# Mixture-of-experts rows gathered by token lists, results added to the output in memory

## The chip, the cores and the metric

The kernel runs on one core of a Trainium2 chip. The metric is the device time of one execution in microseconds (us). The engines are TensorE (PE, its weight loads apart as PEld), VectorE (DVE), ScalarE (ACT), GpSimd (POOL) and SyncE (SP). SP and POOL issue nearly all DMAs, each on a queue of its own: SP on a hardware queue (q1 in the page), POOL on the software queue (q0).

## The reference

A cross-attention block and a mixture of experts, on 8 x 224 = 1792 tokens of width 512:

```python
x = x + L0_xattn_ref(_layernorm(x), ctx_768, ...)        # 16 heads, low-rank additions, 750 context rows
x = x + L0_ffn_ref(_layernorm(x), w_gate, c_fc, c_proj)

# L0_ffn_ref, 8 experts, each token goes to the 2 best
scores = softmax(xf @ w_gate);  weights, idx = top_k(scores, 2)
h = exp_x[e] @ c_fc[e]                  # 512 -> 1536
h = silu(h[:, :768]) * h[:, 768:]
exp_out = h @ c_proj[e]                 # 768 -> 512
out[token] = sum over its 2 experts of weight * exp_out
```

For the inputs given, the experts get 356, 312, 542, 548, 597, 422, 369 and 438 rows, so 3, 3, 5, 5, 5, 4, 3 and 4 steps of 128 rows, 32 in all.

## The kernel before

The program is five blocks, one after the other. Every block has one instruction stream per engine, in the order in which it is written, with semaphores between them; the end of a block waits for all engines. To keep float32 precision, every operand of a large matmul is split into a high part (rounded to the fast format, a copy on ScalarE) and a low part (what is left, a subtraction), and each product is done in three passes.

- `prepare` and `attend`: the weights and the attention of the 8 batches. In each batch SP also writes zeros over a part of `slots_scratch` (`clear_slots`, L986).
- `project` (from L425): for each batch b, two tiles T of 112 tokens. The output projection is `multiply` (L778, 24 matmuls a tile), the residual `residual` (L648, L650), the layer norm `norm` (L657 to L665), then `turn` (L787), `gate` (L796), `choose` (L673 to L690, the two best experts), `rank` (L804, L805, how many earlier tokens went to each expert) and `place` (L698 to L706, the row of each token in `slots_scratch`). POOL then scatters the normed rows there (L573, two indirect DMAs a tile). TensorE's order in batch b is multiply(2b), rank(b-2), turn(b-1), multiply(2b+1), gate(b-1). The attention output of batch b+1 comes in by L510 and is split by ScalarE (`high`, L595) and VectorE (`low`, L640). The weights of expert 0 are split here, one piece a batch (L612, L710).
- `experts` (from L1415): loops over the steps g. SP loads 128 rows of `slots_scratch` (L1500); TensorE turns them (L1626), does the first product (L1650, 36 matmuls) and, one step late, the second (L1638, 18 matmuls); the result `y` goes back to `slots_scratch` (L1504). POOL splits the weights of the next expert alone (L1537 high, L1539 low, 7 pieces of 128x1536) and reloads their buffer `stage` as soon as a part of it is free (L1543). In a step the order on TensorE is: first product of g, turn of the rows of g+1 (`turn_x`), second product of g-1, turn of the activations.
- `combine` (from L1663): each token's two rows are gathered from `slots_scratch` (L1700, 32 indirect DMAs), weighted and added to the residual (L1709, L1712), and stored.

Of the kernel before, what the change touches and what calls it, by code (L numbers as in the profile page):

```python
# [59 lines left out]
MINSTEPS = 2  # L60
# [5 lines left out]
ROOM = E * KMAX + 3  # L66
# [4 lines left out]
ZEROS = [ROOM * b // B for b in range(B + 1)]  # L71
# [352 lines left out]

def project(nc, dram, const):  # L425

    ident, logits, top, stage, pos, table, w1, w2 = (const[k] for k in ("ident", "logits", "top", "stage", "pos", "table", "w1_0", "w2_0"))
    o_loaded, o_high, o_low, out_stored, w1_loaded = (const[k] for k in ("o_loaded", "o_high", "o_low", "out_stored", "w1_loaded"))
    view = late_views(const)
    wo, o_hl, xn, xnT = (view["wo_h"], view["wo_l"]), (view["o_h"], view["o_l"]), view["xn"], view["xnT"]  # L430
    with ExitStack() as ctx:
# [21 lines left out]
        iota = sb("iota_e", [TQ, E])  # L453
        thr = sb("thresholds", [1, KMAX])
# [9 lines left out]
        picked = sb("picked", [TQ, 2, QT, E])  # L464
        posf = sb("posf", [TQ, 2, QT])
# [35 lines left out]
        pos_ready = sem("pos_ready")  # L501
        scattered = [sem(f"scattered{i}") for i in range(XNS)]
# [5 lines left out]
        def _(sp):  # L508
# [16 lines left out]
            for b in range(B):  # L525
# [4 lines left out]
                sp.dma_start(dram["x2"][b], xr[b % XRS]).then_inc(x2_stored[b % XRS], 16)  # L530
                if b >= 1 and b - 1 + XRS < B:
                    sp.wait_ge(xn_done, b * QT)
                    sp.wait_ge(x2_stored[(b - 1) % XRS], 16 * ((b - 1) // XRS + 1))
                    load_x(b - 1 + XRS)
            sp.wait_ge(w0_split, PIECES)
            for dst, src in expert_weights(dram, stage, 1):
                sp.dma_start(dst, src).then_inc(w1_loaded, 16)
            for i in range(XRS):
                sp.wait_ge(x2_stored[i], 16 * len(range(i, B, XRS)))
            for i in range(XNS):  # L540
                sp.wait_ge(scattered[i], 32 * len(range(i, NT, XNS)))

        @block.gpsimd
        def _(pool):
# [4 lines left out]
            nc.gpsimd.memset(ahead[:, :, 0], 0.0).then_inc(const_set, 1)  # L549
            for e in range(E):  # L550
# [17 lines left out]
            def scatter(g):  # L568

                pool.wait_ge(pos_ready, g + 1)  # L570
# [16 lines left out]
        def _(act):  # L587
# [21 lines left out]

            def weights_high(c):  # L610
# [1182 lines left out]
```

## Time and profile before

| | |
|---|---|
| median of 3 runs | 1832.6 us (1827.64 to 1834.66) |
| the profiled execution | 1828.23 us, its span 1826.6 us |
| mean granted clock of TensorE | 0.951 |
| PE busy, PEld busy | 1652.2 us (90%), 1473.5 us (81%) |
| DVE, ACT, POOL busy | 1024.5, 789.6, 652.4 us |
| software queue q0 | 10944 packets, 43.05 MB |
| hardware queue q1 | 109440 packets, 110.89 MB |

The page's slices show three stretches: attention up to about 1145 us with PE full, `project` up to about 1314 us with PE at 8 tenths and less, `experts` up to about 1773 us, PE full again, and at the end `combine` with no PE at all. Busy time is a mean over these; each is to be read by itself. "Idle before, releaser" tells how long an engine sat and what let it go on; a DMA's landing time is counted from its issue.

### The profile page before, as it was taken

Reading aid. Unit: us, or ns where it says so; the run is one execution under the profiler, and the core shown is the slowest. Engines: PE = TensorE matmul, PEld = TensorE weight load, DVE = VectorE, ACT = ScalarE, POOL = GpSimd, SP = SyncE. Lnnn points to the kernel's source line nnn. Section 1 sums busy time; section 2 is a strip of 40 time slices with the busy share of each in tenths; the row PEclk is TensorE's granted clock in tenths of the full one; section 3 lists DMA queues with packets and bytes.
Section 4 is the critical chain, followed back from the end, with each engine's and each line's share of the span. In section 5 each row is a group of like instructions: output and inputs, shape, how many; then the busy total and the mean of one; then the engine's idle time right before and its main releaser. Section 6 shows DMA issues by size and latency. Waiting matters only on the chain. (4 is left out here: it accounts for less than half of the span.)

```text
span 1826.6 us, 29874 instructions
## 1 busy us (share of the span) xinstructions
PE 1652.2 (90%) x11237; PEld 1473.5 (81%) x11238; DVE 1024.5 (56%) x2318; ACT 789.6 (43%) x1802; POOL 652.4 (36%) x772
## 2 busy tenths in 40 slices
PE   6899999999999999999999997877598999999970
PEld 3798998989999989999989996666477888888760
DVE  6577777677677677677687668455411121211115
ACT  4465565656566656556556565221111221221210
POOL 4123233232233232323332322343446633635406
PEclk7899999999999999999999998888799999999995
DMA  6031031040040040130130032744533313313129
GB/s 239 1 87 46 6 101 32 7 125 15 13 118 9 24 110 6 38 102 9 40 91 9 17 94 73 233 131 130 197 133 138 127 51 144 137 42 142 35 69 293
DMA packets 121081, 155.96 MB, mean 85 GB/s; under 512 B 8480, under 2 KB 89776, under 8 KB 120928
## 3 DMA queue, kind: packets, MB, share of 16 engines
q1 hardware_dynamic: 109440, 110.89, 20.1%
q0 software_dynamic: 10944, 43.05, 6.7%
q8 instruction: 77, 1.26, 0.3%
q10 hardware_dynamic: 576, 0.40, 0.1%
q14 instruction: 44, 0.36, 0.1%
HBM read 93.50 MB, written 60.82 MB: 84 GB/s over the span
## 5 line engine op out<-in xcount | busy, mean ns | idle before, releaser
L1650 PE MATMUL ps_h<-w,x_slotsT 128*128 128x512 f32 x1152 | 279.0, 401 | 9.1 <-POOL w L1539 7.5
L1053 POOL TENSOR_TENSOR prob<-ipa_exp,rsum 112x8 f32<-112x8 f32 x128 | 25.8, 202 | 726.5 <-DVE rsum L1252 726.5
L1219 DVE TENSOR_TENSOR pT_l<-ps_ring,pT_h 125x448 fp32r<-125x448 f32 x384 | 237.9, 620 | 64.5 <-ACT pT_h L1106 63.9
L1650 PEld LDWEIGHTS ps_h<-w,x_slotsT 128*128 128x128 f32 x1152 | 218.0, 192 | 58.1 <-issue 8.4
L1362 PE MATMUL ps_ring<-ident,prob 112*125 112x112 f32 x1536 | 230.0, 273 | 2.1 <-DVE pT_l L1219 1.0
L1057 POOL TENSOR_SCALAR prob<-prob,rsum 112x746 f32<-112x746 f32 x256 | 227.5, 901 | 0.0
L1138 ACT ACTIVATE prob<-ps_s,nmax 112x746 f32<-112x746 f32 x256 | 226.2, 886 | 0.0
L1362 PEld LDWEIGHTS ps_ring<-ident,prob 112*125 112x125 f32 x1536 | 209.2, 190 | 6.2 <-issue 3.2
L1106 ACT CAST pT_h<-ps_ring 125x448 fp32r<-125x448 f32 x384 | 207.1, 540 | 10.3 <-PE ps_ring L1362 1.9
L1340 PE MATMUL ps_ring<-ctxT_h,weights 128*128 128x376 f32 x768 | 205.5, 348 | 1.3 <-DVE ctxT_l L1201 1.3
L1380 PE MATMUL ps_ring<-pT_h,V 125*128 125x224 f32 x768 | 182.2, 282 | 27.0 <-DVE pT_l L1219 25.9
L1380 PEld LDWEIGHTS ps_ring<-pT_h,V 125*128 125x128 f32 x768 | 149.5, 195 | 43.5 <-DVE pT_l L1219 41.7
L1612 DVE TENSOR_TENSOR act<-ps_h,act 128x768 f32<-128x768 f32 x32 | 30.7, 958 | 267.5 <-ACT act L1581 267.5
L1380 PE MATMUL ps_ring<-pT_l,V 125*128 125x224 f32 x768 | 178.3, 279 | 0.0
L1354 PE MATMUL ps_ring<-weights,ctxT_h 128*125 128x256 f32 x576 | 174.3, 303 | 0.0
L1396 PE MATMUL ps_s<-K,Q 64*112 64x376 f32 x1536 | 164.3, 345 | 4.3 <-ACT prob L1138 4.3
L1354 PE MATMUL ps_ring<-wv_l,ctxT_h 128*125 128x256 f32 x576 | 162.4, 282 | 0.0
L1354 PE MATMUL ps_ring<-weights,ctxT_l 128*125 128x256 f32 x576 | 161.6, 281 | 0.0
L1380 PEld LDWEIGHTS ps_ring<-pT_l,V 125*128 125x128 f32 x768 | 149.8, 195 | 0.0
L1539 POOL TENSOR_TENSOR w<-stage,w 128x1536 fp32r<-128x1536 f32 x42 | 147.0, 3501 | 3.5
L1638 PE MATMUL ps_y<-w,hT 128*128 128x512 f32 x576 | 141.1, 398 | 1.3 <-DVE hT L1616 1.3
L1396 PEld LDWEIGHTS ps_s<-K,Q 64*112 64x112 f32 x1536 | 122.7, 171 | 19.7 <-ACT prob L1138 3.5
(206 smaller groups left out, 3067.3 us busy)
## 6 DMA issues: line engine op xcount, KB each, us to landing
stage<-in_L_ffn_c_fc POOLq DMA_DIRECT2D x6, 3072.0 KB, 11.3
slots_scratch<-zero SPq DMA_DIRECT2D x5, 3584.0 KB, 14.7
slots_scratch<-zero SPq DMA_DIRECT2D x3, 3840.0 KB, 15.9
stage<-in_L_ffn_c_proj POOLq DMA_DIRECT2D x6, 1536.0 KB, 7.6
x_slots<-slots_scratch SPq DMA_DIRECT2D x34, 256.0 KB, 2.6
slots_scratch<-y SPq DMA_DIRECT2D x32, 256.0 KB, 2.1
oT_scratch<-oT SPq DMA_DIRECT2D x64, 112.0 KB, 2.3
weights<-oT_scratch SPq DMA_DIRECT2D x8, 896.0 KB, 6.7
```

The source lines that it names most:

```text
L1057: last = nc.gpsimd.tensor_scalar(p, p, rsum[:, i, 0, a:a + 1], 1.0, ALU.mult, ALU.mult)
L1106: last = nc.scalar.copy(pT[0][:, 4 * j:4 * j + 4, q * TQ:(q + 1) * TQ], ps[0:KC, 0:4 * TQ].rearrange("p (c n) -> p c n", c=4))
L1138: nc.scalar.activation(prob[:, u % 2, a, :, 2:KH], ps_s[:, a, :, 2:KH], ACT.Exp, bias=nmax[:, u % 2, 0, a:a + 1], accum_out=sums[:, u % 2, ...
L1219: last = nc.vector.tensor_tensor(pT[1][at], ps[0:KC, 0:4 * TQ].rearrange("p (c n) -> p c n", c=4), pT[0][at].bitcast(F32), ALU.subtract)
L1340: mm = nc.tensor.matmul(ps[:, 0:KHP], parts[a][:, c, s * P:(s + 1) * P], ctxT[m][:, c, h, :], start=(i == 0), stop=(i == 3 * CC - 1))
L1354: mm = nc.tensor.matmul(ps[0:KC, 0:VH * DH], ctxT[a][:, c, kc // 3, kc % 3 * KC:(kc % 3 + 1) * KC], parts[m][:, c, g * VH * DH:(g + 1) * V ...
L1362: mm = nc.tensor.transpose(ps[0:KC, i * TQ:(i + 1) * TQ], prob[:, u % 2, a, c // 3, c % 3 * KC:(c % 3 + 1) * KC], ident[0:TQ, 0:TQ])
L1380: mm = nc.tensor.matmul(ps[:, a * N:(a + 1) * N], V[:, s // 2 % 2, c, s % 2 * 2 + a, :], pT[m][:, a * KCN + c, :], start=(i == 0), stop=(i ...
L1396: mm = nc.tensor.matmul(ps_s[:, a, h, 0:KHP], Q[r, s % 2, x, q * TQ:(q + 1) * TQ], K[r, s % 2, m, h, :], start=(i == 0), stop=(i == 2))
L1539: nc.gpsimd.tensor_tensor(low, stage[:, c], high.bitcast(F32), ALU.subtract).then_inc(w_ready, 1)
L1638: mm = nc.tensor.matmul(ps_y[:], hT[:, a, c], W2[buf][:, m, c], start=(n == 0), stop=(n == 3 * FC - 1))
L1650: mm = nc.tensor.matmul(ps_h[:, j], xT[:, a, c], W1[buf][:, m, c, j * 512:(j + 1) * 512], start=(n == 0), stop=(n == 3 * XC - 1))
```

## The change

There is no `slots_scratch` any more, no clearing of it and no `combine`.

- `project` stores the residual into the output itself and the normed rows in order into `xn_scratch` (plain stores by SP). `place` now makes for each token and each of the 8 experts a place and a pair (token number, weight; the weight is 0 where the token does not go there). POOL scatters these pairs of 8 bytes to a list (`list_tokens`, one indirect DMA of 112 rows for each tile and expert): in `project` those of expert 0 and most of expert 1, the others in `experts`. The exponentials of the routing weights move here too, to ScalarE. VectorE, ScalarE and SP have new orders.
- `experts`: SP loads the list of a step twice, for the rows to be read (`list_x`) and for the rows to be added (`list_y`). POOL gathers the 128 rows from `xn_scratch` by an indirect DMA (`gather`) and adds `y` to the output by an indirect accumulating DMA (`add`). ScalarE multiplies by the weight as it copies `y`. In the first two steps of an expert e, POOL also issues 8 list DMAs for expert e+2 each, and in the second it waits for the weights of e+1 to be split and then loads those of e+2. ScalarE and VectorE split the weights of e+1 in these two steps, 3 pieces and then 4. The load of expert 1's weights moves from the end of `project` into `experts`. An expert has at least 3 steps instead of 2 (for these inputs it has that many anyway).

The core of the diff:

```diff
+def list_tokens(nc, dram, const, T, e):
+    place = const["place_no"][:, T, e:e + 1]
+    return nc.gpsimd.indirect_dma_start(out=dram["tokens"], out_offset=bass.IndirectOffsetOnAxis(ap=place, axis=0),
+                                        in_=const["token"][:, T, e], in_offset=None)
 # project, SP
-                sp.dma_start(dram["x2"][b], xr[b % XRS]).then_inc(x2_stored[b % XRS], 16)
+                sp.dma_start(dram["out_pq"][b], xr[b % XRS]).then_inc(x2_stored[b % XRS], 16)
+                for q in range(QT):
+                    T = b * QT + q
+                    sp.wait_ge(xn_done, T + 1)
+                    sp.dma_start(dram["xn"][T], xn[T % XNS]).then_inc(xn_stored[T % XNS], 16)
...
-            sp.wait_ge(w0_split, PIECES)
-            for dst, src in expert_weights(dram, stage, 1):
-                sp.dma_start(dst, src).then_inc(w1_loaded, 16)
...
+            sp.wait_ge(listed, 16 * (2 * NT - LATE))
 # project, POOL
                 for T in groups[g]:
-                    for j in range(2):
-                        nc.gpsimd.indirect_dma_start(out=dram["slots"], out_offset=bass.IndirectOffsetOnAxis(ap=pos[:, j, T:T + 1], axis=0),
-                                                     in_=xn[T % XNS], in_offset=None).then_inc(scattered[T % XNS], 16)
+                    for e in range(1 if T >= NT - LATE else 2):
+                        list_tokens(nc, dram, const, T, e).then_inc(listed, 16)
 # project, ACT
             for b in range(B):
+                if b >= 2:
+                    exponentials(b - 2)
+                if b >= 1:
+                    turned_copy(b - 1)
                 if b + 1 < B:
                     high(b + 1)
-                if b >= 1:
-                    turned_copy(b - 1)
 # project, DVE
             for b in range(B - 1):
-                low(b + 1, 0)
                 if b >= 2:
                     choose(b - 2)
-                low(b + 1, 1)
                 residual(b * QT)
                 if b >= 2:
                     place(b - 2)
-                    weights_low(b - 2)
+                for q in range(QT):
+                    low(b + 1, q)
                 residual(b * QT + 1)
                 norm(b)
+                if b >= 2:
+                    weights_low(b - 2)
 # attend, SP
-                    if s == 3:
-                        clear_slots(b)
 # experts, SP
+            list_x(0)
+            sp.wait_ge(x_loaded, 16)
+            list_x(1)
+            for dst, src in expert_weights(dram, stage, 1):
+                sp.dma_start(dst, src).then_inc(w1_loaded, 16)
+            sp.wait_ge(listed, LATE * 16)
+            def body(buf, before, g, e, k):
+                if k == 0 and not isinstance(e, int):
+                    sp.wait_ge(listed, e * (16 * NT) + LATE * 16)
+                sp.wait_ge(x_loaded, g * 16 + 32)
+                list_x(g + 2)
                 if before is not None:
-                    sp.wait_ge(y_done, g + 1)
-                    store(g - 1)
+                    sp.wait_ge(y_added, g * 16)
+                list_y(g)
 # experts, POOL
+            def body(g, e, k):
+                pool.wait_ge(x_turned, g + 2)
+                gather(g + 2)
+                if not (isinstance(g, int) and g == 0):
+                    add(g - 1)                            # waits for y_done
+                if k is not None and e + 2 < E:
+                    for T in range(k * NT // 2, (k + 1) * NT // 2):
+                        list_tokens(nc, dram, const, T, e + 2).then_inc(listed, 16)
+                    if k == 1:
+                        pool.wait_ge(w_ready, (e + 1) * PIECES)
+                        for i in range(2):
+                            pool.dma_start(*expert_weights(dram, stage, e + 2)[i]).then_inc(w_loaded[i], 16)
 # experts, ACT (DVE alike, with weights_low)
             def out(g):
                 act.wait_ge(y_ready, g + 1)
-                act.wait_ge(y_stored, g * 16 + 16)
-                nc.scalar.copy(y[:], ps_y[:]).then_inc(y_done, 1)
+                act.wait_ge(y_listed, g * 16 + 16)
+                nc.scalar.activation(y[:], ps_y[:], ACT.Copy, scale=y_token[:, 1:2]).then_inc(y_done, 1)
...
                 if before is not None:
                     out(g - 1)
+                if k is not None and not is_last(e):
+                    weights_high(e + 1, 1 - buf, range(k * PIECES // 2, (k + 1) * PIECES // 2))
...
-        combine(nc, dram, const)
```

VectorE in `project`, one turn of the loop over the batches, before (L640 is `low`, L673 to L690 `choose`, L648 and L650 `residual`, L710 the weights of expert 0):

```order
L640 TENSOR_TENSOR weights<-weights 128x8x112
L673 COPY logits<-ps_logits 112x16
L676 MAX top<-logits 112x8 x2
L679 MAX_INDEX idx<-top,logits 112x8 x2
L681 CAST idxf<-idx 112x4
L683 TENSOR_TENSOR hot<-iota_e,idxf 112x16 x2
L687 TENSOR_TENSOR both<-hot 112x16
L688 COPY ahead<-both 112x8
L690 TENSOR_TENSOR ahead<-both 112x8
L640 TENSOR_TENSOR weights<-weights 128x8x112
L648 TENSOR_TENSOR x_ring<-ps_proj,x_ring 112x512
```

And after, the same stretch from the end of the turn before, in whose norm and weights it starts (L670 is `low`, L678 `residual`, L750 the weights of expert 0):

```order
L696 TENSOR_SCALAR ctx_flat<-x_ring,mv,rstd 112x512 x2
L750 TENSOR_TENSOR w_0<-stage,w_0 128x1536
L704 COPY logits<-ps_logits 112x16
L707 MAX top<-logits 112x8 x2
L709 TENSOR_SCALAR minus_top<-top 112x2
L711 MAX_INDEX idx<-top,logits 112x8 x2
L713 CAST idxf<-idx 112x4
L715 TENSOR_TENSOR hot<-iota_e,idxf 112x16 x2
L719 TENSOR_TENSOR both<-hot 112x16
L720 COPY ahead<-both 112x8
L722 TENSOR_TENSOR ahead<-both 112x8
L678 TENSOR_TENSOR x_ring<-ps_proj,x_ring 112x512
```

`choose` no longer stands behind a `low` that waits for the load of the next batch; the two `low` stand together, behind `place`.

POOL in `experts`, inside one expert, before (the end of one part of the weights and the whole of the next):

```order
L1539 TENSOR_TENSOR w_0<-stage,w_0 128x1536
L1543 DMA stage<-in_L_ffn_c_fc 128x4x1536
L1537 TENSOR_SCALAR w_0<-stage 128x1536
L1539 TENSOR_TENSOR w_0<-stage,w_0 128x1536
L1537 TENSOR_SCALAR w_0<-stage 128x1536
L1539 TENSOR_TENSOR w_0<-stage,w_0 128x1536
L1543 DMA stage<-in_L_ffn_c_proj 128x6x512
```

And after, the second step of an expert and the start of its third (L1579 is `gather`, L1586 `add`, L428 `list_tokens`):

```order
L1579 DMA x_rows<-xn_scratch,x_token 128x512
L1586 DMA out<-y,y_token 1792x512
L428 DMA tokens_scratch<-token,place_no 14336x2 x8
L1601 DMA stage<-in_L_ffn_c_fc 128x4x1536
L1601 DMA stage<-in_L_ffn_c_proj 128x6x512
L1614 UNCONDITIONAL_BRANCH
L1614 ISA
L1577 ISA
L1579 DMA x_rows<-xn_scratch,x_token 128x512
```

The transfer of rows for a step, on SP's queue before, now stands on POOL's queue, behind both weight loads.

## Rows read from the trace of the kernel before

**Rows 1.** By stretch: us; PE, PEld, DVE, ACT, POOL busy (count); PEclk, DMA share, GB/s.

```profile
1400.00:1420.00 20.00, 15.14 (x61) 12.12 (x60) 1.58 (x4) 2.64 (x5) 8.37 (x4) 0.83 0.62 238
1420.00:1440.00 20.00, 20.00 (x96) 16.34 (x95) 4.64 (x8) 3.99 (x8) 16.21 (x7) 1.00 0.13 40
...
1773.00:1827.00 54.00, 0.00 (x0) 0.00 (x0) 23.89 (x32) 0.00 (x0) 33.30 (x32) 0.51 0.88 277
```

**Rows 2.** Waits in `project`: who waited on which line, total us, times, longest.

```profile
PE ps_rank L804 <- DVE ahead L690: 21.6, 5, 5.4
```

**Rows 3.** Timeline of `project`: start, duration, engine, line, operation. One batch of DVE and three tiles.

```profile
1192.60 5.78 PE L778 MATMUL ps_proj<-weights 128*112 128x512 f32 x24
...
1193.56 1.00 DVE L665 TENSOR_SCALAR more_xn<-x_ring,mv,rstd 112x512 f32<-112x512 f32 x2
...
1199.60 0.17 DVE L673 COPY logits<-ps_logits 112x16 f32<-112x16 f32 x1
...
1203.15 0.16 DVE L690 TENSOR_TENSOR ahead<-both 112x8 f32<-112x8 f32 x1
...
1205.55 6.85 PE L778 MATMUL ps_proj<-weights 128*112 128x512 f32 x24
...
1213.74 5.78 PE L778 MATMUL ps_proj<-weights 128*112 128x512 f32 x24
```

**Rows 4.** Timeline of one step of `experts`.

```profile
1649.06 0.60 PE L1626 MATMUL ps_x<-ident,x_slots 128*128 128x128 f32 x4
...
1654.90 0.61 ACT L1571 COPY y<-ps_y 128x512 f32<-128x512 f32 x1
...
1662.46 0.60 PE L1626 MATMUL ps_x<-ident,x_slots 128*128 128x128 f32 x4
```

**Rows 5.** Waits of PE in `experts`, 1330 to 1773 us.

```profile
PE ps_h L1650 <- POOL w L1539: 7.5, 2, 4.9
```

**Rows 6.** Timeline, the last two copies of `y`.

```profile
1765.92 0.60 ACT L1571 COPY y<-ps_y 128x512 f32<-128x512 f32 x1
...
1771.26 0.59 ACT L1571 COPY y<-ps_y 128x512 f32<-128x512 f32 x1 [4.74 <-PE ps_y L1638]
```

**Rows 7.** Timeline from the last multiply to the first rows turned.

```profile
1285.11 5.81 PE L778 MATMUL ps_proj<-weights 128*112 128x512 f32 x24
...
1305.47 0.20 DVE L739 TENSOR_TENSOR table<-blocks,iota_steps 1x47 int32<-1x47 f32 x1
...
1317.33 1.11 PE L1626 MATMUL ps_x<-ident,x_slots 128*128 128x128 f32 x4 [16.75 <-DMA x_slots<-slots_scratch]
```

**Rows 8.** The page's DMA issues: count, KB each, median us from issue to landing.

```profile
stage<-in_L_ffn_c_fc POOLq DMA_DIRECT2D x6, 3072.0 KB, 11.3
...
stage<-in_L_ffn_c_proj POOLq DMA_DIRECT2D x6, 1536.0 KB, 7.6
x_slots<-slots_scratch SPq DMA_DIRECT2D x34, 256.0 KB, 2.6
```

**Rows 9.** By tile `stage`: ns min/median/max of one; the splits of a piece.

```profile
L612 ACT CAST w<-stage x6: 1474/1475/1493, 1186.2 to 1285.8; 128x1536 fp32r<-128x1536 f32 x6
L710 DVE TENSOR_TENSOR w<-stage,w x6: 1751/1758/1759, 1187.7 to 1289.2; 128x1536 fp32r<-128x1536 f32 x6
```

**Rows 10.** Timeline, an indirect DMA of POOL beside a split of VectorE.

```profile
1207.84 1.76 DVE L710 TENSOR_TENSOR w<-stage,w 128x1536 fp32r<-128x1536 f32 x1 [1.21 <-ACT w L612]
1208.15 2.26 POOL L573 DMA_INDIRECT slots_scratch<-ctx_flat,pos  x1 [0.30 <-issue]
```

**Rows 11.** Line L573, the scatters: one's duration in ns, and landing.

```profile
L573 POOL DMA_INDIRECT slots_scratch<-ctx_flat,pos x24: 927/936/2262, 1187.3 to 1307.2; - x24
...
DMA to landing us min/median/max: 2.9/4.3/10.7
```

**Rows 12.** Line L1700, the gathers of `combine`: landing.

```profile
DMA to landing us min/median/max: 4.6/8.7/12.9
```

**Rows 13.** SP queue: line L524, expert 0 weights, issued at 1148.8 and 1149.6: landing.

```profile
DMA to landing us min/median/max: 16.3/17.9/19.6
```

**Rows 14.** SP queue: line L530, the 448 KB store behind them, issued at 1159.9: landing.

```profile
DMA to landing us min/median/max: 12.9/12.9/12.9
```

More of the change, by code:

```diff
@@ L453, in project @@
         iota = sb("iota_e", [TQ, E])
+        logits = sb("logits", [TQ, NT, E])
+        top = sb("top", [TQ, NT, 8])
+        ids = sb("ids", [TQ, NT], I32)
+        back = sb("back", [TQ, NT])
+        down0 = sb("minus_top", [TQ, NT])
+        expo = sb("expo", [TQ, XNS, 8])
+        sums = sb("exp_sums", [TQ, XNS])
+        weight = sb("weight", [TQ, 2, QT])
+        hot_w = sb("hot_weight", [TQ, 2, QT, E])
+        idle = sb("unrouted_place", [TQ, QT, E])
         thr = sb("thresholds", [1, KMAX])
@@ L624, in _ @@
             turned_copy(B)
+            for g in range(B - 2, B + 1):
+                exponentials(g)
         @block.vector
@@ L1032, in _ @@
             nc.gpsimd.memset(one[:], 1.0).then_inc(cleared, 1)
-            nc.gpsimd.memset(zero[:], 0.0).then_inc(cleared, 1)
             def kipa_columns(b, number, s):
@@ L1415, in experts @@
 def experts(nc, dram, const):
-    ident, table, stage, logits, top, weight, w1_loaded = (const[k] for k in ("ident", "table", "stage", "logits", "top", "weight", "w1_loaded"))
+    ident, table, stage = (const[k] for k in ("ident", "table", "stage"))
     with ExitStack() as ctx:
@@ L1499, in load @@
-            def load(g):
-                sp.dma_start(xg[:], slots[g] if isinstance(g, int) and g < MINSTEPS else rows(g)).then_inc(x_loaded, 16)
-            def store(g):
-                sp.dma_start(rows(g), y[:]).then_inc(y_stored, 16)
-            sp.sem_inc(y_stored, 16)
-            load(0)
-            sp.wait_ge(x_turned, 1)
-            load(1)
-            def body(buf, before, g, e):
-                sp.wait_ge(x_turned, g + 2)
-                load(g + 2)
+                if isinstance(g, int) and g < MINSTEPS:
+                    return tokens[g]
@@ new lines, in rows, with list_x, list_y @@
+                k = sp.value_load(table[0:1, bass.ds(g + (2 * E + 1), 1)], min_val=0, max_val=E * KMAX - 1)
+                return tokens[bass.ds(k, 1)].rearrange("o p c -> (o p) c")
+            def list_x(g):
+                sp.dma_start(x_token[:], rows(g)).then_inc(x_listed, 16)
+            def list_y(g):
+                sp.dma_start(y_token[:], rows(g)).then_inc(y_listed, 16)
+            list_x(0)
[3 more added lines that the diff above has]
+                sp.dma_start(dst, src).then_inc(w1_loaded, 16)
@@ L1558, in _, with gather @@
-            for e in (E - 2, E - 1):
-                buffer_free(e)
-                experts_weights(e, e % 2, more=(e < E - 1))
+            def gather(g):
+                pool.wait_ge(x_listed, g * 16 + 16)
+                pool.sem_inc(passed, 1)
+                nc.gpsimd.indirect_dma_start(out=xg[:], out_offset=None, in_=dram["xn"].rearrange("t p d -> (t p) d"),
+                                             in_offset=bass.IndirectOffsetOnAxis(ap=x_token[:, 0:1].bitcast(U32), axis=0)).then_inc(x_loaded, 16)
@@ new lines, in _ @@
+            gather(0)
+            for T in range(NT - LATE, NT):
+                list_tokens(nc, dram, const, T, 1).then_inc(listed, 16)
+            pool.wait_ge(x_turned, 1)
+            pool.sem_inc(passed, 1)
+            gather(1)
+            for e in range(E):
+                n = steps_of(pool, e)
+                begin = first_step(pool, e) if e else 0
+                body(begin, e, 0)
+                body(begin + 1, e, 1)
+                with pool.Fori(2, n) as j:
+                    body(begin + j, e, None)
@@ L1562, in _ @@
+            add(all_steps(pool) - 1)
         @block.scalar
@@ L1617, in body @@
                                             hT[:, 0, 3 * j:3 * j + 3].bitcast(F32), ALU.subtract).then_inc(h_split, 1)
+                if k is not None and not is_last(e):
+                    weights_low(e + 1, 1 - buf, range(k * PIECES // 2, (k + 1) * PIECES // 2))
             each_step(dve, body)
@@ L1641, in _, with body @@
             turn_x(0)
-            def body(buf, before, g, e):
-                if before is not None and e is not None:
+            def body(buf, before, g, e, k):
+                if k == 0 and before is not None:
                     pe.wait_ge(w_ready, e * PIECES)
```

246 lines of the change are left out of this document (100 added, 146 removed).

## The prediction

> **What bounds the kernel now.** I read the page's slices first: TensorE is full in attention and in `experts`, not in `project`, and idle in `combine`. So I took the busy time by stretch, then the waits and the timeline of each stretch. In `combine` TensorE does nothing for 54 us and the DMA engines are 0.88 busy [rows 1]. In `project` one wait repeats: TensorE waits 21.6 us, in 5 pieces, for the counts of `choose` [rows 2]; a batch lasts 1213.74 - 1192.60 = 21.1 us [rows 3]. In `experts` a step is 1662.46 - 1649.06 = 13.4 us, TensorE without a gap [rows 4], but for 7.5 us of waits for the weights that POOL splits [rows 5]. Only these three gaps can be won, and a step of `experts` must keep its 13.4 us; whatever is late there is paid in full.
>
> **The end.** Before, the last `y` is copied at 1771.85 [rows 6] and the execution ends at 1828.2. After, that copy must wait for its list, which SP loads only when the add before has landed: second-last copy done 1766.5 [rows 6], POOL 0.3, add landed 6 us after issue, list 2.6 [rows 8], copy 0.6, gives 1776.0; the last add 6.3 more, 1782.3; closing 1.6 (1828.2 - 1826.6): 1784. Gain 44. No row shows an accumulating DMA; nearest are scatters, 2.9 to 10.7 us [rows 11], and gathers, 4.6 to 12.9 [rows 12]. I take 6, between the two medians of 4.3 and 8.7, nearer to the scatters since little else is in flight; twice 2.9 to 10.7 gives a gain of 50 to 35.
>
> **`project`.** `choose(b-2)` no longer stands behind `low`, which waits for a load and for ScalarE; it follows the norm and one weight piece. From the end of a second tile (0): residual, statistics, deviation and norm about 3.3 us (the tile before this batch ended near 1191.3, the norm at 1194.6 [rows 3]), the weight piece 1.76 [rows 9], `choose` 3.7 (1199.60 to 1203.3 [rows 3]; here POOL's bias addition stretched it, an estimate without that is 2.2): counts at 7.3 to 8.8. TensorE gets there at 7.1 (gate from 1191.3 to 1192.6, then 24 matmuls of 5.78 [rows 3]). The wait falls from 4.3 on average [rows 2] to about 1, so 3.3 are won; behind a long wait a tile took 6.85 instead of 5.78 [rows 3], so about 1 more comes back. Take 4.3 a batch, five batches: 21.5. What is late next is `low(b+1)`, now behind `turned_copy` and `place`, done near 14.5, while its matmuls start near 18. The two table loads a batch stand where ScalarE waits anyway. Bounds: nothing, if the wait only moves to another step, and 30, if all waits and cold tiles go. Storing normed rows replaces scattering them twice, and 28 list DMAs replace 32 scatters on POOL. The 8 zero fills hide under attention, where TensorE does not wait for a DMA: 0.
>
> **Between `project` and `experts`.** From the last multiply (1290.9) to the first rows turned it is 26.4 us [rows 7]. VectorE's tail reaches 1305.7, and longer `place` steps add 2; the next block starts about 1 later, since no weight load is now in flight with the scatters; list 2.6 [rows 8]; gather 4.3 [rows 11]: 1315.6 and a fraction, 1 earlier. Bounds -4 to +3. Expert 1's weights then come behind `list_x(1)` and land near 1334 (19.6, as in [rows 13], behind 1314), when ScalarE turns to them; cost 0.
>
> **`experts`, the split.** POOL's 7 pairs per expert go. ScalarE's share is 7 x 1.475, VectorE's 7 x 1.758 [rows 9]. With T = 0 at `turn_x` of an expert's first step, ScalarE is free at 6.45 (end of the `y` copy [rows 4]); 4 pieces end at 12.35, inside 13.4. VectorE ends 15.0, 0.6 late for its next product, which TensorE needs only about 3 later. Cost 0, and the 7.5 us of waits [rows 5] go with their cold clock: in the 20 us with a 4.86 us gap the granted clock is 0.83 and 61 matmuls end, against 96 at 1.00 [rows 1]; 35 x 0.208 = 7.3, so 2.4 beyond the gap. Gain 9.9. If ScalarE overran, each expert would pay; 1 us of cover is left.
>
> **`experts`, POOL's queue.** This is the step that costs. In the second step POOL issues 8 lists, then both weight loads, and only behind them the gather whose rows TensorE turns three steps after T = 0, at 3 x 13.4 = 40.2. An indirect DMA takes 0.94, and with the gap of 0.3 1.24 [rows 10, 11]. Lower bound: first step, add issued at 7.7 (6.45 + 1.24), 8 x 1.24 to 17.6; second step, gather, add at 21.1, lists to 31.0, loads from 31.3. Upper bound: an indirect DMA of POOL that starts beside a VectorE split took 2.26 and ended 0.81 behind it [rows 10]; with 3 and then 4 splits beside the lists that makes 35.7. I take 33.7, the middle, since back-to-back splits are in no row. Landing: 3072 KB 11.3, 1536 KB 7.6 [rows 8], so the second adds 3.7, the gather's 256 KB 0.6: 15.6 if it goes in order. SP's queue shows that order: expert 0's weights landed at 1169.2 [rows 13], and a 448 KB store issued at 1159.9 landed 12.9 later, 1172.8, behind them [rows 14]. The gather lands at 49.3, 9.1 late (6.7 to 11.1). With 2.4 of cold clock that is 11.5 an expert, for experts 0 to 5 (two loads each): 69.
> By the Trainium skill ("DMA: Bandwidth & Descriptors", "SWDGE vs HWDGE vs iDMA") only one software queue is allocated, so loads and gather share rings; no row here shows POOL's queue mixed. Its section "Anatomy of one DMA — SWDGE (gpsimd) path" fits 2.0 us plus the bytes at 436 GB/s, an estimate of 13.4 for all three; the sum would be 13 lower (2.2 x 6). The rows give 15.6, and I use these.
>
> **Sum** on the profiled execution: 1828.2 - 44 - 21.5 - 1 - 9.9 + 69 = 1820.8, so -7.4. The median is 4.4 above it: 1825.
>
> **Rivals.**
> A (forecast): the gather stands in the queue, 1825.
> B: the gather is served beside the loads. For: SP's small loads land in 2.6 [rows 8] while POOL's big ones run. Against: that is another queue. Then the gather, issued behind the lists at about 36, lands 4.3 to 8.7 later, late by 0.1 to 4.5; with the clock at most 7 an expert, say 2.5: 1832.6 - 76.4 + 15 = 1771.
> C (slower): the accumulating add. It must read, add and write, and y copy (0.6), POOL's start (0.3), landing L, SP (0.3), list (2.6) form a ring that turns once a step. It decides from L = 13.4 - 3.8 = 9.6 on; the scatters' longest is 10.7 [rows 11]. At L = 11, 1.4 x 31 = 43, beside the queue's 69 less an overlap of some 10: 1858. At 12.9 [rows 12] 59 more: 1917. Against: medians of 4.3 and 8.7.
> D: the new order in `project` does not bring `choose` forward, because the norm chain or `place` (three more dependent steps) ends last: A without the 21.5, 1847.
>
> **Numbers.** A 0.52, B 0.20, C 0.16, D 0.12. About 0.5% (9 us) is what a measurement of this kernel can tell from none: 1823 to 1842. A alone ranges from 1800 to 1850 (6 x 2.2 either way, `project` +-10, end +-8); of its 0.52, 0.25 is below 1823, 0.18 within, 0.09 above 1842. B is faster, C slower, D 0.04 within and 0.08 slower. Faster 0.45, same 0.22, slower 0.33. The range 1765 to 1870 takes in A, D, nearly all of B and C's lower part.
>
> **What would show it.** Right: no TensorE row for 9 us ahead of one `turn_x` an expert, the fourth counted from its first step, for experts 0 to 5, put down to the DMA of `x_rows`, six of them, with granted clock below 1 behind each; list DMAs of 2 us beside splits; TensorE's wait for the counts in `project` a few us in all; the end 12 us behind the last second product. Wrong: these gaps absent (B), a gap in every step with `y` waiting for `y_token` (C), batches of `project` still 21 us (D). A gap of 4 or 17 us would mis-size the term alone, each us being worth 6.

## The result and the profile after

The changed kernel takes 1838.49 us in the median (1835.65 to 1841.67, 10 runs), the kernel before 1829.45 beside it (1827.64 to 1834.66): ratio 1.0047, 95% interval 1.0035 to 1.0058. It is slower by half a per cent, 9 us, where 7 faster were forecast. The profiled executions differ by 1835.65 - 1828.23 = 7.4 us, and all sums below are made against these two.

The page of the changed kernel: span, busy times, three of the slices, and the first DMA issues (the last number of these is the median from issue to landing).

```profile
span 1833.9 us, 30100 instructions
...
PE 1659.8 (91%) x11237; PEld 1473.5 (80%) x11238; DVE 1070.9 (58%) x2362; ACT 871.6 (48%) x1886; POOL 608.0 (33%) x826
...
PE   6899999999999999999999997996877797979797
...
PEclk9899999999999999999999998897888898989899
...
stage<-in_L_ffn_c_fc POOLq DMA_DIRECT2D x6, 3072.0 KB, 13.2
stage<-in_L_ffn_c_proj POOLq DMA_DIRECT2D x6, 1536.0 KB, 16.4
```

The slice of `combine` at the end, a 0 before, is a 7, and `experts` (from about slice 29 of the 40 on) has dips. The first of these two waits of TensorE names them; the second, in `project`, is just as long in the kernel before (total, times, longest):

```profile
PE ps_x L1690 <- DMA x_rows<-xn_scratch,x_token: 88.5, 12, 12.9
...
PE ps_proj L822 <- POOL ahead L568: 3.1, 1, 3.1
```

Of the 88.5 us, 12.8 are the first gather, which stands in the transition. The other 75.7 are new. The timeline of expert 3 shows one (start, duration; in brackets the wait and what ended it):

```profile
1493.31 0.60 PE L1690 MATMUL ps_x<-ident,x_rows 128*128 128x128 f32 x4
...
1515.04 5.11 DVE L1668 TENSOR_TENSOR w<-stage,w 128x1536 fp32r<-128x1536 f32 x3 [1.31 <-ACT w L1636]
1516.95 2.36 POOL L428 DMA_INDIRECT tokens_scratch<-token,place_no  x1 [0.30 <-issue]
...
1528.40 0.85 POOL L1601 DMA_DIRECT2D stage<-in_L_ffn_c_fc  x1
1529.21 0.94 POOL L1601 DMA_DIRECT2D stage<-in_L_ffn_c_proj  x1
1530.45 1.04 POOL L1579 DMA_INDIRECT x_rows<-xn_scratch,x_token  x1 [0.30 <-issue]
...
1546.08 1.11 PE L1690 MATMUL ps_x<-ident,x_rows 128*128 128x128 f32 x4 [11.43 <-DMA x_rows<-xn_scratch,x_token]
```

Here T = 0, the `turn_x` of the expert's first step, is 1493.31. POOL issues the loads at T + 35.1 and the gather behind them at T + 37.1; it lands 15.6 later, and TensorE has stood still for 11.43 us. Six such waits are there, in experts 0 to 5: 11.89, 12.86, 10.77, 11.43, 12.61, 11.66, in sum 71.2. Here is one batch of `project` for comparison with [rows 3]:

```profile
1192.44 5.78 PE L822 MATMUL ps_proj<-weights 128*112 128x512 f32 x24
...
1195.99 0.17 DVE L704 COPY logits<-ps_logits 112x16 f32<-112x16 f32 x1
...
1197.73 0.16 DVE L722 TENSOR_TENSOR ahead<-both 112x8 f32<-112x8 f32 x1
...
1199.11 5.82 PE L822 MATMUL ps_proj<-weights 128*112 128x512 f32 x24
...
1206.28 2.10 PE L822 MATMUL ps_proj<-weights 128*112 128x512 f32 x8
```

The batch lasts 13.84 us instead of 21.1, `choose` runs under the first tile, and both tiles take 5.8 (the last row is cut off where the view ends).

| stretch | before | after | measured | forecast |
|---|---|---|---|---|
| last multiply of `project` ends | 1290.9 | 1260.75 | -30.2 | -21.5 |
| to the first rows turned | 26.4 | 24.7 | -1.7 | -1 |
| first to last `turn_x`, 32 steps | 442.75 | 526.1 | +83.4 | +59.1 |
| last `turn_x` to the end of the execution | 68.15 | 24.1 | -44.1 | -44 |
| sum | | | +7.4 | -7.4 |

### The profile page after: what moved, and what is told of

Read it like the earlier page. It is cut to its first block and busy times, and to the rows that moved or that the text cites. A ratio compares the mean times of both kernels' runs of the same rounds, so it can differ in the third digit from the quotient of the medians.

```text
span 1833.9 us, 30100 instructions
## 1 busy us (share of the span) xinstructions
PE 1659.8 (91%) x11237; PEld 1473.5 (80%) x11238; DVE 1070.9 (58%) x2362; ACT 871.6 (48%) x1886; POOL 608.0 (33%) x826
## 3 DMA queue, kind: packets, MB, share of 16 engines
q1 hardware_dynamic: 50368, 59.84, 11.7%
q0 software_dynamic: 17248, 45.79, 10.6%
## 5 line engine op out<-in xcount | busy, mean ns | idle before, releaser
L1714 PE MATMUL ps_h<-w,x_rowsT 128*128 128x512 f32 x1152 | 280.0, 401 | 1.4 <-DVE x_rowsT L1661 1.4
L1714 PEld LDWEIGHTS ps_h<-w,x_rowsT 128*128 128x128 f32 x1152 | 215.9, 190 | 52.7 <-DVE x_rowsT L1661 1.8
L428 POOL DMA_INDIRECT tokens_scratch<-token,place_no x128 | 146.1, 1141 | 48.1 <-issue 35.7
L1702 PE MATMUL ps_y<-w,hT 128*128 128x512 f32 x576 | 151.8, 419 | 1.3 <-DVE hT L1678 1.3
L1164 ACT ACTIVATE ipa_exp<-ipa_shifted 112x8 f32<-112x8 f32 x128 | 26.7, 209 | 252.0 <-DVE ipa_shifted L1273 252.0
## 6 DMA issues: line engine op xcount, KB each, us to landing
stage<-in_L_ffn_c_fc POOLq DMA_DIRECT2D x6, 3072.0 KB, 13.2
stage<-in_L_ffn_c_proj POOLq DMA_DIRECT2D x6, 1536.0 KB, 16.4
```

What stands on the lines that cost most here:

```text
L428: return nc.gpsimd.indirect_dma_start(out=dram["tokens"], out_offset=bass.IndirectOffsetOnAxis(ap=place, axis=0), in_=const["token"][:, T, ...
L1702: mm = nc.tensor.matmul(ps_y[:], hT[:, a, c], W2[buf][:, m, c], start=(n == 0), stop=(n == 3 * FC - 1))
L1714: mm = nc.tensor.matmul(ps_h[:, j], xT[:, a, c], W1[buf][:, m, c, j * 512:(j + 1) * 512], start=(n == 0), stop=(n == 3 * XC - 1))
```

## The experiments

Each run is of one kernel; "wait" means a wait of TensorE for `x_rows` without the first. The kernel before, run beside them, took between 1828.8 and 1830.6 in the median; the changed kernel was not run beside them, so a difference from its 1838.49 is good to a few us.

**1. The order of `project` alone.** DVE and ACT of `project` go in the order of the kernel before, all else is as changed (the edit shows DVE in part; the weight pieces and ScalarE's `high` move back too).

```diff
 # project, DVE
+                low(b + 1, 0)
                 if b >= 2:
                     choose(b - 2)
+                low(b + 1, 1)
...
-                for q in range(QT):
-                    low(b + 1, q)
```

> Only the order of VectorE and ScalarE in project is put back to that of before (low, choose, low, and the attention rows' high ahead of the turned copy); the lists, stores and the rest are as after the change. Theory: the new order is worth what I predicted for it, 4.3 us a batch, so this kernel is 18 to 25 us slower than the changed one, 1856 to 1863, with TensorE again waiting for the counts about 4 us a batch. Rival: the 32 us by which the experts start earlier come from what is moved off the block's end (expert 1's weights, fewer scatters), and the order is worth less than 8: 1838 to 1846.

1872.74 us, ratio 1.0236 (1.0216 to 1.0256), 34 above the changed kernel. The wait for the counts is back, and longer than the 21.6 of [rows 2]:

```profile
PE ps_rank L847 <- DVE ahead L722: 27.2, 5, 8.4
```

The order is worth 34 us, more than the 18 to 25 expected here and more than my upper bound of 30 in the prediction. That the longer `place` makes the old order's wait longer is likely, but no run took it out.

**2. The weight loads on ScalarE's queue.**

```diff
 # POOL
-                    if k == 1:
-                        pool.wait_ge(w_ready, (e + 1) * PIECES)
-                        for i in range(2):
-                            pool.dma_start(*expert_weights(dram, stage, e + 2)[i]).then_inc(w_loaded[i], 16)
 # ACT, end of body
+                if k == 1 and not (isinstance(e, int) and e + 2 >= E):
+                    act.wait_ge(w_ready, (e + 1) * PIECES)
+                    for i in range(2):
+                        act.dma_start(*expert_weights(dram, stage, e + 2)[i]).then_inc(w_loaded[i], 16)
```

> The loads of the weights of expert e+2 are issued by ScalarE on its own hardware queue, at the same point of the second step (behind the last split), instead of by POOL behind the lists. Everything else is as after the change. Theory (the gather stands behind both loads in POOL's one queue): the six waits of 10.8 to 12.9 us on the DMA of x_rows go to 0 to 3 us each, the cold clock behind them goes too, so the time falls from 1838 by 70 to 83 us, to 1755 to 1768. Rival (the bandwidth is shared, the order does not matter): the loads now start some 6 us earlier, but the gather still shares the engines with them and lands 8 us or more behind its issue; waits of 4 to 8 us stay, 1790 to 1815. Rival (POOL is late with the gather because of its 16 lists): nothing moves, as lists and gather keep their places; 1830 to 1840.

1809.24 us, ratio 0.9892 (0.9869 to 0.9915): the rival's range. The six waits fell only to 4.4 to 8.7. The gather was quick (4.8 us), but went out late, as its list was missing:

```profile
y_token<-tokens_scratch SPq DMA_DIRECT2D x1, 1.0 KB, 10.6
x_token<-tokens_scratch SPq DMA_DIRECT2D x1, 1.0 KB, 12.1
...
1522.84 0.99 POOL L1581 DMA_INDIRECT x_rows<-xn_scratch,x_token  x1 [7.74 <-DMA x_token<-tokens_scratch]
```

The first two rows are DMA issues of 1506 to 1530 us, beside the loads: a list of 1 KB lands after 10.6 and 12.1 us, on SP's queue, where in the changed kernel it takes 1.7 in the median.

**3. The loads ahead of the lists.** POOL issues the loads, still on its own queue, before the 8 lists of the second step.

```diff
                 if k is not None and e + 2 < E:
+                    if k == 1:
+                        pool.wait_ge(w_ready, (e + 1) * PIECES)
+                        for i in range(2):
+                            pool.dma_start(*expert_weights(dram, stage, e + 2)[i]).then_inc(w_loaded[i], 16)
                     for T in range(k * NT // 2, (k + 1) * NT // 2):
                         list_tokens(nc, dram, const, T, e + 2).then_inc(listed, 16)
-                    if k == 1:
-                        pool.wait_ge(w_ready, (e + 1) * PIECES)
-                        for i in range(2):
-                            pool.dma_start(*expert_weights(dram, stage, e + 2)[i]).then_inc(w_loaded[i], 16)
```

> POOL issues both weight loads of an expert's second step ahead of the 8 lists instead of behind them; the queue is the same. The loads can go at about T = 29 (last split done) instead of 35, with T = 0 at the first step's turn of rows. Theory (order in the queue): the loads have landed by 45 to 47, the gather, issued behind the lists at about 40 to 42, lands at 46 to 48; waits fall from 11.9 to 5 to 7 us each, so the time falls by 30 to 42, to 1796 to 1808. Rival (the lists ahead of the gather on POOL decide): the gather is issued 5 us later than now because POOL waits for the splits before it starts the lists, waits grow, 1845 or more.

1798.78 us, ratio 0.9818 (0.9795 to 0.9841), waits of 2.65, 5.08, 6.62, 4.72, 5.50 and 5.39, in the theory's range. All of TensorE's waits for rows, with the first:

```profile
PE ps_x L1690 <- DMA x_rows<-xn_scratch,x_token: 49.6, 12, 13.0
```

Queue and bytes are the same, only the gather stands 12 us behind the loads instead of 2: what counts is how long before the rows are due the loads go out.

**4. Where the weights lie.** In the changed kernel an undisturbed step takes 13.72 us; before, it took 13.40 on one weight buffer and 13.69 on the other. The steps are 32, so this is some 5 us. The changed kernel has new small tiles ahead of the weights; two pads of 32 bytes make the weights start at multiples of 64 bytes again.

```diff
+        sb(ctx, "pad_left", [P, 8])
```

> Two pads of 32 bytes a partition, one on either side of SBUF, so that the expert weights (and most other tensors) start at multiples of 64 bytes instead of 32 beyond one; nothing else. Before the change steps of experts on one weight buffer (start at a multiple of 64) lasted 13.40 us and on the other (32 beyond) 13.69; after it both start 32 beyond and all steps last 13.72. Theory (the start of the moving operand modulo 64 sets this): all undisturbed steps last 13.40, so 32 x 0.3 = about 10 us less, 1828. Rival (which buffer or which loop body it is, or the splitting beside it): steps stay at 13.7, 1838.

1837.81 us, ratio 1.0043 (1.0028 to 1.0058), steps of 13.68 to 13.69. The address theory fell; what sets 13.40 or 13.7 stays open.

**5. Free the gather's list from the add.** As 2, and ScalarE also loads `y_token`, at the end of its body; SP loads only `x_token`.

```diff
 # SP
-                    sp.wait_ge(y_added, g * 16)
-                list_y(g)
 # ACT, end of body
+                    act.wait_ge(y_added, g * 16)
+                act.dma_start(y_token[:], rows(act, g)).then_inc(y_listed, 16)
```

> Edit: as in act_loads ScalarE issues the weight loads on its own queue, and in addition ScalarE, not SP, loads the list for the scaling and the add (y_token), so that SP's load of the next gather's list (x_token) no longer stands behind the add and that list. Theory (what is left in act_loads is a chain of small transfers: add landed, y_token, x_token, then the gather): the gather of the step that waits goes out when POOL is free, some 7 us earlier; the six waits of 4.4 to 8.7 fall below 1.5 each, 1755 to 1772. Rival (the small transfers and the gather are slowed by the 4.7 MB of loads that run beside them, in whatever queue): the waits stay at 3 or more each, 1785 to 1809.

1813.42 us, ratio 0.992 (0.9896 to 0.9943): outside both ranges, and neither as the theory nor for the rival's reason. The waits for rows nearly went (25.2 in all with the first 13.2), and another came in their place, 26.0 for the product on VectorE, which waits for ScalarE, which stands still until the add has landed.

**6. The same with each gather one body earlier.**

```diff
                 for T in lists[:early]:
                     list_tokens(nc, dram, const, T, e + 2).then_inc(listed, 16)
+                if e < E - 1:
+                    gather_when_free(g + 3)
                 for T in lists[early:]:
                     list_tokens(nc, dram, const, T, e + 2).then_inc(listed, 16)
```

> Edit: as token_chain, and in addition POOL issues each gather one body earlier (the gather of step g+3 between the token lists of body g), so that POOL's lists no longer hold it either. Theory: none of the six waits is left beyond a fraction of a us, and the gather has a whole step of slack: 1750 to 1765. Rival (shared bandwidth): one step of slack covers a landing of 10 us as well, so both agree on this kernel unless the small transfers take more than 13 us; what the rival adds is that it must lie 15 or more below token_chain, while by the theory it lies 0 to 10 below.

1821.78 us, ratio 0.995 (0.9933 to 0.9967), slower than 5 and against both expectations. TensorE's wait for rows is down to 1.1 us in `experts`, and ScalarE holds the step instead. The row of waits, and a piece of ScalarE's timeline:

```profile
PE ps_a L1695 <- DVE act L1679: 50.5, 13, 8.7
```

```profile
1611.20 0.69 ACT L1625 ACTIVATE y<-ps_y,y_token 128x512 f32<-128x512 f32 x1
1626.04 0.36 ACTq L1652 DMA_DIRECT2D y_token<-tokens_scratch  x1
1626.76 0.81 ACT L1641 ACTIVATE act<-ps_h 128x768 f32<-128x768 f32 x1 [14.87 <-issue]
```

"Issue" hides a wait that the profile does not put down to anyone; the row ahead of it, the list that may go only when the add has landed, does. The add issued at 1612.71, beside the loads, landed 12.5 later. The one before, issued at 1593.96 when VectorE's three splits began, with eight lists just ahead of it in POOL's queue and no load in flight, took 10.8. Both are beyond the 9.6 us from which my rival C decides, though it took no hold in the changed kernel: there the add's median is 5.1, and behind the six late ones (15.3 to 16.6, behind the loads) no wait follows in the next step.

**7. The gather ahead of the loads.** The changed kernel with the edit of 6 and the loads still at the end of POOL's second body.

> Edit to the changed kernel: POOL issues each gather one body earlier, ahead of the weight loads that stand in the same queue; the loads stay on POOL. Theory (what counts is what stands behind the loads in POOL's queue): the gather that waited 12 us is now ahead of them; the add behind them lands about 53 us after the expert's first turned rows, then come its list, the next x list and the gather after that, near 60 to 65, needed at 54: a wait of 5 to 9 moves to the next step, 1790 to 1815. Rival (the loads take bandwidth from the gather, whatever the order): the wait stays in its step and near 12, 1830 to 1842.

1906.71 us, ratio 1.0436 (1.041 to 1.0461), far above both ranges. The wait moved to the next step, as the theory said, but it is 14.4 to 19.2 us instead of 5 to 9, and in five of the six experts a second one of 4.8 to 10.3 came ahead of it. The timeline of POOL and SP:

```profile
1675.63 0.94 POOL L1610 DMA_DIRECT2D stage<-in_L_ffn_c_proj  x1
1676.88 1.70 POOL L1586 DMA_INDIRECT out<-y,y_token  x1 [0.30 <-issue]
1694.68 0.34 SPq L1545 DMA_DIRECT2D y_token<-tokens_scratch  x1
1696.22 0.34 SPq L1542 DMA_DIRECT2D x_token<-tokens_scratch  x1
...
1698.73 1.00 POOL L1579 DMA_INDIRECT x_rows<-xn_scratch,x_token  x1 [20.16 <-DMA x_token<-tokens_scratch]
```

The add, now first behind the loads, lands after 17.0 us. SP waits for it, then loads `y`'s list, then the gather's; only then does the gather go, 22 us behind the add. What stands right behind the loads lands 15 to 17 us after its issue (here and in the changed kernel), and an add drags the next gather with it.

**8. No accumulation.** The indirect DMA to the output stores instead of adding, so the kernel leaves out the sum of a token's residual and two experts.

```diff
-                                             in_=y[:], in_offset=None, compute_op=ALU.add).then_inc(y_added, 16)
+                                             in_=y[:], in_offset=None).then_inc(y_added, 16)
```

> Edit to the changed kernel: the indirect DMA to the output stores instead of accumulating, which leaves the addition of an expert's rows to what is there out of the computation; all else is the same. Theory (the queue, not the accumulation, is what costs): POOL issues it in 1.0 instead of 1.6 and it lands in 4 instead of 5 us; the loads go out about 1.2 earlier in each of six experts and the end is 2 to 3 shorter: 1826 to 1834, waits of 10 to 11.5 us stay. Rival (the accumulation holds the queue or the memory): waits of 5 or less, under 1805.

1831.39 us, ratio 1.0011 (0.9996 to 1.0027), within the theory's range. The six waits were 9.0, 8.6, 5.8, 11.7, 9.5 and 10.6, 2.7 less on average: four of them shorter than I said, and none as short as the rival wants. The small waits between them grew from 4.5 to 11.8 in all, and no run shows why.

**9. The loads' bytes alone.** All as changed, but 32 KB a load; the kernel leaves out nearly all the weights of experts 2 to 7 and multiplies by older ones.

```diff
-                            pool.dma_start(*expert_weights(dram, stage, e + 2)[i]).then_inc(w_loaded[i], 16)
+                            dst, src = expert_weights(dram, stage, e + 2)[i]
+                            pool.dma_start(dst[:, 0, 0:64], src[:, 0, 0:64]).then_inc(w_loaded[i], 16)
```

> Edit to the changed kernel: of each of the twelve weight loads that POOL issues in the experts only 32 KB are loaded, so that experts 2 to 7 multiply by the weights of expert 1 for the most part; every instruction, wait and issue stays where it was. This takes the loads' transfer time alone away. Theory (the gather waits for the bytes that stand ahead of it): the six waits near 11.9 fall to 0 to 1 each, with the cold clock behind them, 71 + 12 and the 4 of small waits, and the run to 1745 to 1760. Rival (POOL's lists and the accumulating add, which land in 7 to 11 beside the splits, hold the gather by themselves): waits of 3 or more are left in each expert, above 1770.

1770.42 us, ratio 0.9679 (0.9647 to 0.9711): 68 us less than the changed kernel, with no instruction moved. The waits' row:

```profile
PE ps_x L1691 <- DMA x_rows<-xn_scratch,x_token: 30.7, 9, 13.1
```

Without the first, 17.6 us are left of 75.7. So the bytes ahead of the gather cost 58 us of wait and some 10 of clock and the like. The other 17.6 I had put at nothing; POOL's lists and the chain through the add stand ahead of these gathers, but no run took them out, so that they are the cause is argued. The time ends at the rival's bound, with waits (4.4 at most) between the two.

**10. The copy of `y` behind the splits.** As 5, with `y_token` loaded ahead of ScalarE's pieces, and `y` copied behind them.

```diff
                 if before is not None:
-                    out(g - 1)
+                    list_y(g - 1)
                 if k is not None and not is_last(e):
                     weights_high(e + 1, 1 - buf, range(k * PIECES // 2, (k + 1) * PIECES // 2))
+                if before is not None:
+                    out(g - 1)
```

> Edit: the weight loads and the list of the add (y_token) on ScalarE's queue, as in token_chain, but ScalarE copies y behind its three weight pieces instead of ahead of them, and loads y's list just ahead of these pieces, where the add before has long landed, instead of at the end of a body. Theory (in token_chain ScalarE stood still until an add landed that had started beside VectorE's splits and took 11 us): no wait of ScalarE for the add, an add that starts behind the splits lands in 4 to 6 us, TensorE's waits 0 to 3 in each of six experts, 1755 to 1780. Rival (the 1 KB lists and the gather beside 4.7 MB of loads are the limit): lists that land in 8 to 12 leave a wait of 4 to 8 in each expert, 1790 to 1815.

1815.49 us, ratio 0.992 (0.9894 to 0.9945), just above the rival's range, with five waits of 9.2 to 10.8 (and one of 2.6), longer than the rival's 4 to 8. This is the cleanest view of sharing. The gather goes out 0.7 us ahead of the loads, on another queue, and these are the DMA issues of 1507 to 1509 us:

```profile
stage<-in_L_ffn_c_fc ACTq DMA_DIRECT2D x1, 3072.0 KB, 18.2
stage<-in_L_ffn_c_proj ACTq DMA_DIRECT2D x1, 1536.0 KB, 21.5
x_rows<-xn_scratch,x_token POOLq DMA_INDIRECT x1, 9.8
out<-y,y_token POOLq DMA_INDIRECT x1, 11.5
```

A gather lands in 15.6 behind the loads (changed kernel, expert 3), in 9.8 beside them and in 3.4 with small loads (median of run 9). By these figures the queue is worth 6 us of the 12, the shared engines the other 6. The Trainium skill ("DMA: Bandwidth & Descriptors", "Queues, rings and completion order") has each DMA engine take turns between its queues, a packet at a time; the gather's 9.8 against 15.6 agrees.

**11. Loads first, and the gather among the lists.** Edits of 3 and 6 together.

> Edit to loads_first: POOL issues the gather of step g+3 in body g, behind the weight loads and 3 of the 8 lists instead of behind all 8. Theory (one queue, served in order: the gather lands with or just behind the loads, 15.6 to 17 after them, wherever among the lists it stands): loads 13.4 after the expert's second turned rows, the gather needed 13.4 later still, a wait of 2 to 4 in place of 4.7 to 6.6, 1780 to 1795. Rival (the ring through the add decides: add, its list, the gather's list, the gather): waits stay or grow, since the gather now blocks POOL ahead of the add, 1800 to 1860.

1839.53 us, ratio 1.0053 (1.0027 to 1.008), the rival's: 40 slower than 3, with waits of 8 to 15. At 1452.45 POOL reaches the loads only 8.4 us before the next rows are due (in run 3 14.5 or more in every expert), and then it waits 10.7 us at the gather, whose list is loaded beside the loads.

**12. The two loads parted.** As 3, but the large load goes out when the four pieces it overwrites are split, and the small one in the first step of the next expert.

```diff
+                if k == 1 and e + 2 < E:
+                    pool.wait_ge(w_ready, e * PIECES + FC_PIECES)
+                    pool.dma_start(*expert_weights(dram, stage, e + 2)[0]).then_inc(w_loaded[0], 16)
+                if k == 0 and 1 <= e < E - 1:
+                    pool.wait_ge(w_ready, e * PIECES)
+                    pool.dma_start(*expert_weights(dram, stage, e + 1)[1]).then_inc(w_loaded[1], 16)
```

> Edit to loads_first: the two weight loads of an expert are parted. POOL issues the 3072 KB load in the expert's second step as soon as the four pieces it overwrites are split (one piece into that step's splits, not three), and the 1536 KB load only in the first step of the next expert; both ahead of the lists. Theory (what costs is the bytes that are still in flight when a gather is due): the large load goes out 3.4 us earlier and has 3.7 us less behind it, some 7 us, where loads_first waits 4.7 to 6.6; the small load lands 7.6 after an issue near 8 us into a step and the next gather is due 20 us after it. Waits of 0 to 2 in six experts, 1752 to 1775. Rival (every load costs the step in which it flies, through the lists and the add beside it, whatever its place): the small load makes a second wait of 2 to 4 per expert and the total stays at 1785 to 1810.

1772.81 us, ratio 0.9691 (0.9669 to 0.9712): 3.1% faster than the kernel before and 66 us faster than the changed one, with the full computation. The waits' row and one of the small ones:

```profile
PE ps_x L1692 <- DMA x_rows<-xn_scratch,x_token: 35.6, 11, 12.8
```

```profile
1504.30 1.64 POOL L1586 DMA_INDIRECT out<-y,y_token  x1 [0.30 <-issue]
1506.26 0.66 PE L1692 MATMUL ps_x<-ident,x_rows 128*128 128x128 f32 x4 [1.10 <-DMA x_rows<-xn_scratch,x_token]
```

22.8 us of waits are left, in 10 pieces of up to 5.2 where I had expected 0 to 2 in each of six experts, close to the 17.6 of the run with hardly any bytes. That the same 4608 KB an expert cost almost nothing when no gather is due right behind them is what shows the cause.

## Why the prediction was wrong, step by step

- **The end: right.** -44.1 for -44. The add's landing, which no row of before showed, is 5.1 in the median (5.0 and 4.7 for the last two), against the 6 taken; its issue 1.59 on POOL, against 0.94.
- **`project`: right mechanism, too small.** `choose` came forward: the waits of [rows 2] fell from 21.6 to 0.8. I had spread them over five batches, 4.3 each, but the fifth is a wait of 1.2 behind the last multiply (at 1295.55); four batches had 5.0 to 5.4 each, and all of it went, where I counted 3.3. The clock was undersized as well: in the batch of [rows 3] TensorE's busy time fell from 16.15 at a granted 0.84 to 13.84 at 1.00, 2.3 us where I counted 1. That is 7.3 for this batch and 30.2 for the four, past my bound of 30. Run 1, with 34, agrees.
- **The transition: right.** -1.7 for -1.
- **POOL's weight waits: right, on a wrong count.** TensorE has no wait for weights left in `experts`, and no step is longer by ScalarE's or VectorE's splits: where an expert has splits but no lists, its steps take 13.73. But an expert's weights are six pieces and not seven, here and in the description of the change (`stage` has 4 + 2 of them, and each engine makes 42 splits for seven experts), so each of the two steps has three, and the cover is larger than I reckoned.
- **POOL's queue: the step that failed. Right mechanism, the term mis-sized, and this turned the sign.** I took 9.1 us late and 2.4 of cold clock, 69 in all. Measured: 11.9 late on average and a next step of 15.3 to 16.4 instead of 13.72, in sum 11.9 over six, so 71.2 + 11.9 = 83.1. Two choices made the difference. The loads went out at T + 34.1 to T + 37.9 in the six experts (35.1 in expert 3), 36.2 on average, where I took the middle, 33.7: with the 1.6 of each add the lists took more than my upper bound of 35.7 allowed, which even counts four splits in the second step where there are three. And the gather's rows were there 18.1 us after the first load went out, where I took 15.6 (in expert 3 the two loads landed after 12.9 and 16.2). Against this, the rows were due at T + 42.4 on average and not at 40.2, since the steps ahead had become longer: 9.1 + 2.5 + 2.5 - 2.2 = 11.9. Here 14 of the 14.8 us between forecast and profile went.
- **What I had left out.** Five waits of up to 2.1, in sum 4.5: POOL is full of lists in two steps of each expert, which is the likely reason why the next gather is late as well, and run 9 shows such waits to stay when the bytes are gone. And the step of 13.72 instead of 13.55 on average, some 5 us, whose cause is open (run 4).

So the excess of `experts` is 83.4 - 59.1 = 24.3 (14 + 4.5 + 5, and the rest within rounding), and 9.4 came back in `project` and the transition: 14.8 = 24.3 - 9.4 with the 0.1 of the end. Of the rivals, B (served beside the loads) would not have been 1771 either: run 10 has the gather beside the loads at 9.8 us, beyond the 8.7 that B allowed, and a time of 1815. C (the add) decides nothing here, but it does as soon as the add stands behind many lists or meets the loads (runs 6 and 7). D fell.

## What to carry to other kernels

When a step with a deadline (a gather for the next tile) shares a queue with a large load, ask only what is ahead of it and how long before it is due. Moving the load, without a byte less, was worth 40 us in run 3 and 66 in run 12; moving the gather instead, or changing the queue, made the next member of the chain late (runs 2, 5, 6, 7 and 11). And where an unknown lies between two bounds and every piece that could stretch it is seen to be there, take the upper one, not the middle.

## What the runs showed of the hardware

- A hardware queue of its own does not shield a small transfer: lists of 1 KB landed after 10.6 and 12.1 us beside 4608 KB of loads on another engine's queue (run 2), and after 1.7 with small loads (median of two each in run 9, 1500 to 1530 us).
- An accumulating indirect DMA of 128 rows of 2 KB takes POOL 1.59 us to issue. It landed in 4.9 (median of run 9), in 10.8 behind eight lists and with three splits of VectorE beginning with it (run 6), in 11.5 beside the loads (run 10) and in 17.0 behind them (run 7).
- In the case of 10.8, little moved on the DMA engines while the splits ran. The stretches of run 6, columns as in [rows 1]:

```profile
1594.00:1596.00 2.00, 2.00 (x10) 1.60 (x9) 1.70 (x2) 2.00 (x3) 1.70 (x2) 1.00 0.01 1
1596.00:1598.00 2.00, 2.00 (x10) 1.61 (x9) 2.00 (x3) 1.02 (x1) 1.70 (x2) 1.00 0.36 10
1598.00:1600.00 2.00, 2.00 (x13) 1.63 (x12) 1.40 (x1) 0.00 (x0) 1.70 (x2) 1.00 0.70 24
1600.00:1602.00 2.00, 2.00 (x11) 1.64 (x10) 0.00 (x0) 0.00 (x0) 0.21 (x1) 1.00 0.54 89
```

The add is issued at 1593.96 and the splits end at 1599.4. For the first 2 us nearly nothing moves; then the engines are busy at 10 and 24 GB/s, and at 89 once the splits are over. The Trainium skill ("DMA: Bandwidth & Descriptors", "SWDGE vs HWDGE vs iDMA") says that GpSimd writes its rings in a memory from which VectorE locks it out in its 2-port perf mode. The first of these rows would fit that, but the splits alone do not make an add late. Expert 6 has the same three splits in each of its first two steps and no lists: there the adds of run 6 (1728.72 and 1742.40), issued 0.6 ahead of the splits, landed in 4.9 and 4.7, and those of the changed kernel (1736.65 and 1750.52) in 4.4 and 4.7. In the first step of earlier experts, with the lists behind the add and the splits 0.3 to 0.6 behind it, run 6 has 5.5 to 6.8 (1500.05, 1579.57 and 1660.71). What sets the 10.8 apart is the eight lists ahead of it in POOL's queue; no run took them alone away, so that they are the cause is argued and not shown.
- The granted clock is lower where TensorE had gaps: the batch of `project` without its wait ran at 1.00 instead of 0.84, and `experts` with its waits (1285 to 1811.5 us) at 0.93, where [rows 1] have 1.00 in an undisturbed stretch.
